# A two-layer graph network on one core: the two halves of y made at other tiles of the attention unit

### What is the reference?

```python
def gat_layer(x, graph, W, b):
    h = x @ W
    s = jnp.einsum('bnd,bmd->bnm', h, h) * graph
    s = jnp.where(s == 0.0, NEG_INF, s)
    a = jax.nn.softmax(s, axis=2)
    return jnp.einsum('bnm,bmd->bnd', a, h) + b
heads = jax.vmap(lambda W, b: gat_layer(flow_x, graph, W, b))(Wh, bh)
...
x = jax.nn.leaky_relu(cat, negative_slope=0.01)
out = gat_layer(x, graph, W_out, b_out)
```

### Which lines change?

y is made over another distance. Its first half is made at tile 7 of unit v for unit v+2, behind `turn(v, 7)`, and taken by VectorE at the end of tile 7. Its second half is made at tile 0 of unit v for unit v+1 (in the place where the first was), its high part is taken by ScalarE at tile 1 instead of 3, and its low part by VectorE at tile 2 instead of 3, behind the mask of tile 4. The first half of unit 1 is made ahead of the loop. Unit 62 is taken out of the last loop, because what it makes is for the output layer (`after_out`), and unit 70 makes no first half (`nearly`), since there is no unit 72. The number of instructions per unit is the same, and so is what they compute.

```diff
@@ ScalarE, unit
-                    if t == 3 and not last:
+                    if t == 1 and not last:
                         take_y(v + 1, 1)
...
@@ TensorE, unit
                     if t == 0 and not last:
-                        pe.wait_ge(s("y_out"), 2 * v + 2)
-                        if not first:
-                            pe.wait_ge(s("z"), v)
-                        make_y(v + 1, 0, next_out)
-                    if t == 2 and not last:
                         pe.wait_ge(s("y_out"), 2 * v + 3)
                         make_y(v + 1, 1, next_out)
+                    if t == 7 and not last and not nearly:
+                        pe.wait_ge(s("y_out"), 2 * v + 4)
+                        make_y(v + 2, 0, next_out if after_out is None else after_out)
...
             x_t_parts(2)
+            pe.wait_ge(s("y_out"), 2)
+            make_y(1, 0, False)
             x_t_parts(3)
...
-            with pe.Fori((B - 1) * HEADS + 3, B * HEADS - 1) as v:
+            with pe.Fori((B - 1) * HEADS + 3, B * HEADS - 2) as v:
                 unit(v)
             v0 = B * HEADS
+            unit(v0 - 2, after_out=True)
             unit(v0 - 1, next_out=True, back=0)
...
@@ VectorE, unit
-                    if t == 1 and not last:
-                        take_y_high(v + 1)
...
-                    if t == 1 and not last:
-                        take_y_low(v + 1, 0)
+                    if t == 2 and not last:
+                        take_y_low(v + 1, 1)
                     if t == 2 and not first:
                         invert(v - 1, 1)
-                    if t == 3 and not last:
-                        take_y_low(v + 1, 1)
...
                     if t == 5:
                         invert(v, 0)
+                    if t == 7 and not last and not nearly:
+                        take_y_high(v + 2)
+                        take_y_low(v + 2, 0)
...
             x_parts(3)
+            take_y_high(1)
+            take_y_low(1, 0)
             dve.wait_ge(s("cur_scale"), 1)
```

More of the change, by code:

```diff
@@ L513, in take_back, with unit @@
                 act.activation(x2[:, b], ps[:, 7, :].bitcast(FP16), ACT.Copy).then_inc(s("h_x2"), 1)
-            def unit(v, first=False, last=False, out_unit=False, h_batch=None, prev_out=None, next_out=None, back=None):
+            def unit(v, first=False, last=False, out_unit=False, h_batch=None, prev_out=None, next_out=None, after_out=None, nearly=False, back=None):
                 prev_out = out_unit if prev_out is None else prev_out
@@ L565, in _ @@
             unit((B - 1) * HEADS + 2)
-            with act.Fori((B - 1) * HEADS + 3, B * HEADS - 1) as v:
+            with act.Fori((B - 1) * HEADS + 3, B * HEADS - 2) as v:
                 unit(v)
             v0 = B * HEADS
+            unit(v0 - 2, after_out=True)
             unit(v0 - 1, next_out=True, back=0)
@@ L573, in _ @@
             for b in range(2, B - 1):
-                unit(v0 + b, out_unit=True, back=b + 1)
+                unit(v0 + b, out_unit=True, nearly=(b == B - 2), back=b + 1)
             unit(v0 + B - 1, last=True, out_unit=True)
@@ L1492, in _ @@
             unit((B - 1) * HEADS + 2)
-            with dve.Fori((B - 1) * HEADS + 3, B * HEADS - 1) as v:
+            with dve.Fori((B - 1) * HEADS + 3, B * HEADS - 2) as v:
                 unit(v)
             v0 = B * HEADS
+            unit(v0 - 2, after_out=True)
             unit(v0 - 1, next_out=True, back=0)
```

### What does the profiler show before the change?

One profiled execution on the slowest core, in us unless ns is written; L12 is line 12 of the kernel. 1 busy time (PEld: TensorE's weight loads), 2 busy tenths in 40 slices (PEclk: granted clock), 3 DMA queues, 4 the chain that ended last, 5 costly groups with the idle time before them and its releaser, 6 DMA issues.

```text
span 2123.1 us, 40546 instructions
## 1 busy us (share of the span) xinstructions
PE 1857.8 (88%) x10439; PEld 982.1 (46%) x10446; DVE 1551.9 (73%) x2831; ACT 1512.8 (71%) x2262; POOL 1414.8 (67%) x964
## 2 busy tenths in 40 slices
PE   7887666289999999999999999999999999999994
PEld 5443222144544554454455455445445545554552
DVE  4558997777776776777677677777767777776776
ACT  3214444278887887888788788878878887887883
POOL 0117997248786776878677677767867776786672
PEclk9979998689999999999999999999999999999997
DMA  8000000045544544544454454545445454454553
GB/s 211 28 0 1 0 0 1 10 80 95 102 86 79 112 81 79 105 93 94 79 104 84 79 109 84 104 79 95 91 78 108 84 105 88 84 105 76 94 90 70
DMA packets 635430, 166.97 MB, mean 79 GB/s; under 512 B 631920, under 2 KB 633200, under 8 KB 635376
## 3 DMA queue, kind: packets, MB, share of 16 engines
q1 hardware_dynamic: 629824, 165.10, 40.8%
q10 hardware_dynamic: 5552, 1.20, 0.4%
HBM read 13.13 MB, written 2.10 MB: 7 GB/s over the span
## 4 chain that ended last, share of the span: by engine, by line
PE 64%; DVE 15%; issue 9%; POOL 6%; ACT 2%; SPq 1%; DMA 1%; DVEq 1%; POOLq 0%; ACTq 0%
PE ps L827 18%; PE ps L840 13%; PE ps L857 11%; DVE masked L1372 7%; PE ps L862 6%; PE ps L879 4%; PE ps L898 3%; PE ps L639 2%; DVE y_lo L1418 2%; POOL adjT L1581 2%; POOL tmp_d L1577 2%; PE ps L869 2%; POOL d_lo L1626 2%; PE ps L887 1%; DVE osum L1397 1%
## 5 line engine op out<-in xcount | busy, mean ns | idle before, releaser
L1372 DVE CUSTOM_DVE_ANT_0 masked<-ps,adj_mask,cur_scale 128x1024 f32<-128x1024 f32 x576 | 737.1, 1280 | 210.6 <-PE ps L827 201.8
L1626 POOL TENSOR_TENSOR d_lo<-probs,d_hi 128x1024 f16<-128x1024 f32 x288 | 615.2, 2137 | 51.7 <-ACT d_hi L463 51.6
L1618 POOL TENSOR_SCALAR zm<-zc 128x512 f32<-128x512 f32 x142 | 272.5, 1919 | 371.1 <-ACT zc L491 318.0
L827 PE MATMUL ps<-ax,y_hi 128*128 (+1 forms) x1152 | 349.6, 385 | 1.1 <-ACT ax L545 1.1
L827 PE MATMUL ps<-ax,y_lo 128*128 (+1 forms) x1152 | 345.7, 382 | 0.0
L454 ACT ACTIVATE probs<-masked,shift 128x1024 f32<-128x1024 f32 x288 | 331.1, 1150 | 13.7 <-DVE shift L1376 2.3
L454 ACT ACTIVATE probs<-masked,neg_max 128x1024 f32<-128x1024 f32 x288 | 329.8, 1145 | 0.2
L840 PE MATMUL ps<-ident,probs 128*128 128x128 f32 x2304 | 307.0, 277 | 19.9 <-DVE ax L1425 14.9
L463 ACT ACTIVATE d_hi<-probs 128x1024 f16<-128x1024 f32 x288 | 304.4, 1057 | 20.3
L840 PEld LDWEIGHTS ps<-ident,probs 128*128 128x128 f32 x2304 | 268.1, 143 | 96.4 <-DVE pt L1384 24.1
L471 ACT ACTIVATE pt<-ps 128x512 f32<-128x512 f32 x288 | 171.3, 595 | 161.0 <-PE ps L840 160.8
(11 more groups left out here) (258 smaller groups left out, 2469.3 us busy)
## 6 DMA issues: line engine op xcount, KB each, us to landing
pt_hi<-d_hi SPq DMA_TRANSPOSE x288, 3.3
pt_lo<-d_lo SPq DMA_TRANSPOSE x288, 3.3
adjT<-in_adjT SPq DMA_DIRECT2D x8, 512.0 KB, 7.2
tmp_d<-in_adj SPq DMA_DIRECT2D x8, 512.0 KB, 3.4
x_nat<-in_x SPq DMA_DIRECT2D x8, 256.0 KB, 7.8
out<-x SPq DMA_DIRECT2D x4, 512.0 KB, 4.5
mask_t<-in_HT SPq DMA_DIRECT2D x2, 256.0 KB, 4.5
w_all<-in_WhT ACTq DMA_DIRECT2D x2, 256.0 KB, 6.2
```

The lines of the kernel that those rows point to most:

```text
L827: last = nc.tensor.matmul(ps[:, 2 * (t % 2) + c, :], at(y, v % 2, slice(t * P, t * P + P)), at(ax, batch_of(v, out_unit), slice(c * HALF, ...
L1372: nc.vector.tensor_tensor_reduce(out=masked[:, t % 2, :], in0=ps[:, 2 * (t % 2):2 * (t % 2) + 2, :].rearrange("p a b -> p (a b)"), in1=adj ...
L1618: g.tensor_scalar(zm[:], zc[:, cc, :], 0.0, -0.99, ALU.min, ALU.mult).then_inc(s("zm"), 1)
L1626: g.tensor_tensor(d_lo[:, t, :], probs[:, t, :], d_hi[:, t, :], ALU.subtract).then_inc(s("d_lo"), 1)
```

### How long did it take before?

| what | value |
|---|---|
| median of 3 runs | 2122.21 us (2117.36 to 2123.9) |
| profiled execution, its own time | 2125.12 us |
| its span, first to last instruction | 2123.1 us |
| mean granted TensorE clock | 0.959 |
| TensorE (PE) busy | 1857.8 us, 88% |
| ScalarE (ACT) busy | 1512.8 us, 71% |
| VectorE (DVE) busy | 1551.9 us, 73% |
| GpSimd (POOL) busy | 1414.8 us, 67% |

### Faster or slower?

Faster: a run takes 1.7% less time than it did.

The changed kernel took **2087.11 us** (median of 4 runs, 2085.93 to 2088.25), against 2122.34 us for the kernel before (4 runs). The ratio is 0.9832, with an interval of 0.9817 to 0.9847: 35.2 us faster. The forecast was 2093 with a range of 2075 to 2117. The profiled execution took 2086.42 us, its span 2084.2, at a mean granted clock of 0.962.

A forecast was written before the change was run, and what follows sets the result against it. TensorE's wait for y was taken as first bound, ScalarE's chain as next. Plain units gain 0.39 + 0.11 = 0.50 us, times 55 27.5, plus 2 for units transposing back: 29.5 off, 2093 us, range 2075 to 2117.

The forecast's parts named there:

- The wait for y goes: TensorE's wait before the second half of y, 1.25 us in a plain unit, 68.2 us in all, would be gone.
- ScalarE is next in line, so only a part comes back: Before tile 4's transposes, ScalarE's weights are late next, so only 0.39 of the 1.25 us comes back there.
- Part A: Plain unit from the end of tile 7's transposes to the start of tile 4's: from 12.29 to 11.9 us.
- part B: Plain unit from the start of tile 4's transposes to the end of tile 7's: 9.58 us, to lose 0.11.
- the new wait: TensorE would stand about 0.9 us before tile 4's transposes for ScalarE's weights, in each of 55 units.
- the hand-over to TensorE: From ScalarE's weights of tile 4 being ready (11.84) to TensorE's transposes: bounded by 11.99 or 11.89, taken as 11.9.
- The 0.21 us wait for `shift` is filled by the cast: The second half's cast, moved to tile 1 on ScalarE, fills the 0.21 us in which it waited for VectorE.
- The pair on VectorE costs nothing: The first half's two splittings, 0.69 us each, move into VectorE's idle time ahead of `fold_sum`, with 0.7 us of cover.
- The clock stays: TensorE's granted clock would stay at 1.00 despite a wait of 0.9 us before tile 4's transposes.
- The rival: Clock falls at the wait before tile 4's transposes: 1.55 us more in 55 units, 85 us, giving 2178; chance 0.04.
- The units that transpose back: Seven units whose weights come no earlier; ScalarE's 0.31 us idle goes: 0.3 us each, 2 us in all.
- Units with `make_h`, first and last unit: Eight units with `make_h` gain nothing, as both halves stay in TensorE's busy stretch; prologue and one unrolled unit cost nothing.

The follow-up runs named there:

- the first: Changed kernel with the second half of y put back (made at tile 2, cast by ScalarE at tile 3), only the first half moved: 2106.97 us.
- the fourth experiment: Changed kernel with the cast of the second half of y moved from ScalarE to VectorE, ahead of the mask of tile 4: 2062.07 us.
- 24 casts: Changed kernel with 24 unused casts of 20 columns on ScalarE ahead of the cast of the second half of y: 2247.68 us (one run).

### Why was the prediction right, and where it was off?

**The wait for y goes:** right. It left the table of waits, and the second half finds the low part of the first ready.

**ScalarE is next in line, so only a part comes back:** right, and shown from both sides. a cast of 0.47 us more on ScalarE makes a unit 0.45 longer, 0.43 us more on TensorE changes nothing, and the chain without the cast is 0.37 shorter, as is the unit. Part A came out at 11.88 (forecast 11.9), part B at 9.46 (9.47), the new wait at 0.84 (0.9), the unit 0.53 shorter (0.50). That part A fits so closely is in part luck, as two small errors cancel: ScalarE was ready at 1250.06 - 1238.31 = 11.75 us instead of 11.84, and the hand-over to TensorE took 0.13 instead of 0.06. By the rule that the prediction weighed from the Trainium skill ("Perfetto Trace Analysis", "Optimization Strategy"), the repeated gap on the busiest engine was the thing to close. The trace agrees that it was the place, but a gap of 1.25 us gave 0.53: its worth ended at the engine that was 0.67 us behind.

**The 0.21 us wait for `shift` is filled by the cast:** right. Left in place it comes back (1.21 us from `hi` to the weights in the first and the fourth experiment), which makes the second half's move worth 0.24 us per plain unit.

**The pair on VectorE costs nothing:** right, with 0.65 us of cover left (forecast 0.7). Made later, it costs 0.74 us per plain unit, as the run with the half behind `weigh` shows.

**The clock stays:** right, at 0.84 us. "TensorE: Matmul & The Clock Gate" of the Trainium skill, section "A second HAM failure mode: psum-queue depth-cycling", has brief frequent idling bring the clock to swing. With a wait of 0.84, 1.29 or 1.72 us in every plain unit the trace shows no swing. With 24 casts it agrees with the page: there the rows go to and fro between a way of 3.19 and one of 4.55 us. The rival let the length of the wait decide, 2.10 us for a fall; that does not hold, since the clock fell behind some waits of 2.1 us and not behind others.

**The units that transpose back:** the term that was mis-sized. I put them at 0.3 us each because "the weights come no earlier"; they gained 0.90. I took ScalarE for the late one there, but it was TensorE. In the kernel before, unit 64, timelines of PE and ACT:

```profile
1904.83 0.39 PE L885 MATMUL ps<-ax,fold 128*128 128x512 f16 x1 [0.98 <-DVE y_lo L1418]
...
1908.35 0.62 PE L938 MATMUL ps<-ident,ax 128*128 128x128 f16 x8 [0.38 <-DVE y_lo L1418]
...
1909.67 1.04 PE L840 MATMUL ps<-ident,probs 128*128 128x128 f32 x8
```

```profile
1908.50 0.19 ACT L454 ACTIVATION_READ_ACCUMULATOR probs<-masked,neg_max 128x1 f32 x1
```

The weights were ready at 1908.69, and TensorE started their transposes at 1909.67, 0.98 us later, because it had stood for y twice in this unit: 0.98 us before the second half and 0.38 before the transposes back. After, such units have neither wait, and the transposes of the weights wait 0.53 us for ScalarE (1874.47). For the seven this is about 4 us of the 6 by which the forecast was too high.

**Units with `make_h`, first and last unit:** put at nothing. The pairs of periods around `make_h` gained 5.9 us where the terms of a plain and a back unit would make about 3.8. Some 3.3 us of the 5.9 are the two falls of the clock that did not come after, which is luck as far as the forecast goes; no experiment took the rest apart. The last period lost 0.9 us, in one row, timeline of PE after:

```profile
2040.30 0.59 PE L858 MATMUL ps<-pt_hi,x 128*128 128x512 f16 x2 [1.14 <-DMA pt_lo<-d_lo]
```

The same wait for a DMA transpose was 0.26 us before. Why it is later relative to the unit was not tried. With the 0.7 us at the entry these ends nearly cancel what `make_h` gave.

### What carries over to other kernels?

Before you price a wait, look at the next place where the waiting engine meets another, and read how late it comes there: the wait is worth no more than that, less the hand-over, plus what the edit takes off the other engine's chain and less what it puts ahead of it. Here that is 0.67 - 0.13 + 0.31 - 0.44 = 0.41 us: the chain from `low_sum` to the weights went from 9.64 to 9.33 us and starts 0.44 later in part A. An edit that relieves the second bound is worth nothing until the first is gone (2126.8 against 2124.1) and a good deal afterwards (2062 against 2087), so try it again after each change. And read special units apart: who is late there may be another engine than in the unit that you took as the pattern.

### What was unexpected of the hardware?

Small casts from PSUM on ScalarE cost little each: 8 of 128 x 60 held it for 0.82 us and 24 of 128 x 20 for 1.62 (from their start to that of the next instruction), about 0.10 and 0.07 us apiece, against 0.47 for one of 128 x 480. The same columns cut in eight thus cost 1.7 times one cast, and in 24 3.4 times.

Waits of the same length are not followed by the same clock. With 24 casts, plain units that each wait 2.1 us go in turn through their next rows at granted clocks of 1.00 and 0.69, and of the six units with `make_h` that wait 2.1 us all were stretched in the profile before and four in the one after. A single stretched unit says little about the others: count them.
